# Earlier loads at the end of a gate stage: six weight blocks, the output projection's weights, and twelve input buffers for eight

## Chip, cores and metric

One Trainium2 chip, all 8 cores. Each core runs the same program on its own eighth of the batch and shares nothing with the others but the chip. A time is device microseconds of the slowest core, from its first to its last instruction.

## What is computed

One layer over an input of 8 × 2048 × 1024 in float32: a gated linear attention and a four-step feed-forward block, both from the same normalised input, added to the residuals. Cut from the reference:

```python
xn = _layernorm(x)
# attention: normalises again, 8 heads of 64
q, k, v = heads(xn2 @ Wq), heads(xn2 @ Wk), heads(xn2 @ Wv)
alpha = sigmoid(heads(xn2 @ Wa + ba)); k = k / max(norm(k), 1e-12)
S = alpha[..., None] * S + k[..., None] * v[..., None, :]      # scan over 2048 steps
o = einsum('bhji,bhj->bhi', S, q);  attn = o @ Wo + xn
# feed-forward, ternary weights with a scale for each output
h = silu(tlin(xn, w1)) * tlin(xn, w2)      # 1024 -> 4096
h = gelu(tlin(h, h1)); h = gelu(tlin(h, h2))   # 4096 -> 4096
ffn = tlin(h, w3)                              # 4096 -> 1024
out = x + attn + ffn
```

## The kernel before

A core has one sequence of 2048 tokens and works on it in two passes (`h` = 0 and 1) of 1024 tokens. A pass has three stages.

The **gate stage** computes h = silu(w1)·w2. It has 64 slots `k` on TensorE, two for each of the 32 blocks of 128 outputs (`i = k // 2`). From block 6 (first pass) or 2 (second pass) up to block 27 a block is done with seven products of sub-blocks, P1 to P7 (L1020), for which VectorE makes sums of the weights (`w_sum`, L1392 to L1403); the others are plain products (L979). Between the gate products the slots carry the attention: the projections a, k, q, v up to slot 34, then the scan in slots 39 to 46 (semaphore `pe_o` counts it), and then the output projection with the weights `wo`: one group of four matmuls (L1174) in each of the slots 47 to 62. For each such group j there is a piece of the transposed input, `xf_t`, 128x512 in float32. SyncE loads it (L715), GpSimd adds the normalised input to it (`add_xn`, L804), VectorE adds the projection's result in slot 48 + j (L1557), and SyncE stores it to a scratch tensor `res` (L723).

The **two 4096 x 4096 layers** follow, in steps `g` of 20 products (L1250), whose weights come in eight blocks of 256 KB for each step (a12, a22, ... a21) into 16 buffers `aslot`. The blocks of the first step, g = 0, are loaded in the gate stage. The last stage is w3 (L1258).

GpSimd issues all weight transfers: w1b and w2b of the gate blocks (L784, L786; three pairs of buffers), the projections' weights wp (L793), wo (L881) and aslot (L817). They convert float32 to bfloat16 on the way. Its program is one queue written out by hand: for `i` from 3 to 31 it first waits until block i − 3 is done, issues w1b and w2b of block i, and then does what the `if i == ...` lines name. An instruction that waits holds back all behind it. SyncE's queue is the same for the input pieces and the stores, which are not converted. So the place in these two queues sets the time of every load.

What matters here of GpSimd's loop, before:

```python
if i == 23:
    gp.wait_ge(pe_o, NCH * h + 4)
    gp.dma_start(out=wo[:, :], ...)
if i >= 25:
    add_xn(h, 2 * i - 50)
    add_xn(h, 2 * i - 49)
if i == 24:
    load_a(h, 0, "a12")
    load_a(h, 0, "a22")
```

Of the kernel before, what the change touches and what calls it, by code (L numbers as in the profile page):

```python
# [7 lines left out]
F32 = mybir.dt.float32  # L8
# [5 lines left out]
D = 1024  # L14
# [5 lines left out]
NTT = TH // 512  # L20
NDC = D // 128
NIC = DI // 128
# [7 lines left out]
N_U = NHC * NTT  # L30
N_W = NDC * NTT


# [233 lines left out]
def u_done(h, i):  # L267
    return u_count(h, max(k for k, u in enumerate(U_UNIT[h]) if u[0] == i))


# [42 lines left out]
def build_program():  # L313
# [22 lines left out]
    with ExitStack() as ctx:  # L336
# [203 lines left out]
        top = at10  # L540
        xf_t = [sb(f"xf_t{i}", [128, 512], F32) for i in range(8)]

# [141 lines left out]


        def proj_loads(h, j):
            return 16 * (len(PROJ) // 2 * h + j // 2 + 1)
# [5 lines left out]
        def sync_program(sp):  # L693
# [8 lines left out]
            for h in range(2):  # L702
# [5 lines left out]
                def load_xf(j):  # L708
                    if j == 0:
                        sp.wait_ge(ac_ci, NIC * (h + 1))  # L710
                    elif j == 4:
                        sp.wait_ge(pe_o, NCH * (h + 1))
                    elif j >= 8:
                        sp.wait_ge(res_st[j % 8], 16 * (2 * h + j // 8))
                    sp.dma_start(out=xf_t[j % 8][:, :], in_=rows(xf_d, j // NTT, j % NTT)  # L715
                                 ).then_inc(xf_ld[j % 8], 16)


                for j in range(8):
                    load_xf(j)  # L720
                for j in range(N_W):
                    sp.wait_ge(ve_wo, N_W * h + j + 1)
                    sp.dma_start(out=rows(res_d, j // NTT, j % NTT), in_=xf_t[j % 8][:, :]  # L723
                                 ).then_inc(res_st[j % 8], 16)
                    if 3 <= j and j + 5 < N_W:
                        load_xf(j + 5)
                for j in range(8):
# [42 lines left out]
        def gpsimd_program(gp):  # L770
# [26 lines left out]
            def add_xn(h, j):  # L797
                xt = xf_t[j % 8][:, :]
                gp.wait_ge(xf_ld[j % 8], 16 * (4 * h + j // 8 + 1))
                if h:  # L800
                    gp.wait_ge(ve_xe, NT128)
                else:
                    gp.wait_ge(ac_xe, NT128)
                gp.tensor_tensor(xt, xt, cols(xn, j // NTT, j % NTT), ALU.add).then_inc(gp_xf, 1)  # L804
# [53 lines left out]
            for h in range(2):  # L858
# [13 lines left out]
                for i in range(3, NHC):  # L872
                    load_u(h, i)

                    for j in range(2, len(PROJ)):
                        name, p = PROJ[j - 2]
                        if 2 * i - 4 <= {"a": A_AT, "k": K_AT, "q": Q_AT}[name][p] + 2 < 2 * i - 2:
                            load_proj(h, j)
                    if i == 23:
                        gp.wait_ge(pe_o, NCH * h + 4)  # L880
                        gp.dma_start(out=wo[:, :], in_=wo_d.rearrange("q c o -> q (c o)")).then_inc(wo_ld, 16)  # L881

                    if i >= 25:
                        add_xn(h, 2 * i - 50)
                        add_xn(h, 2 * i - 49)
                    if i == 22:
# [4 lines left out]
                        op.then_inc(gp_pad, 1)  # L891
                    if i == 24:
                        load_a(h, 0, "a12")
                        load_a(h, 0, "a22")
                    if i == 26:
                        load_a(h, 0, "a13")
                        load_a(h, 0, "a11")
                    if i == W_END - 1:
                        load_a(h, 0, "a24")
                        load_a(h, 0, "a23")  # L900
                    if i == W_END + 2:
                        load_a(h, 0, "a21")
                        load_a(h, 0, "a14")
                add_xn(h, N_W - 2)
                add_xn(h, N_W - 1)

                for g in range(N_SP):
# [419 lines left out]
        def vector_program(ve):  # L1327
# [150 lines left out]
            def slots(h):  # L1478
                for k in range(0 if h else EARLY, SLOTS):
# [73 lines left out]
                    if 0 <= j < N_W:  # L1553
                        xt = xf_t[j % 8][:, :]
                        ve.wait_ge(pe_wo, N_W * h + j + 1)
# [893 lines left out]
```

## Time and profile before

| | |
|---|---|
| time, median of 3 runs | 2617.78 us (2348.71, 2617.78, 2701.7) |
| span of the profiled execution, slowest core (core 4) | 2352.1 us |
| spans of the eight cores | 2335.0 to 2352.1 us |
| TensorE busy | 2281.6 us, 97% |
| VectorE, ScalarE, GpSimd busy | 1401.4, 890.0, 413.3 us |
| converting transfers (GpSimd's queue) | 195.08 MB, 61.2% of 16 DMA engines |
| SyncE's transfers | 42.03 MB, 7.1% |

The profiled execution has no time of its own beside its span. Shares are means over the span; the stages have different ones. The gate stage of the first pass ends near 326 us on core 4, that of the second near 1498 us.

### The profile page before, as it was taken

How to read it: one execution, taken by the hardware profiler on the slowest of the kernel's cores; microseconds unless marked ns; L12 is line 12 of the kernel's file. 1: busy time of each engine (PE TensorE's matmuls, PEld its weight loads, DVE VectorE, ACT ScalarE, POOL GpSimd, SP SyncE). 2: the span in 40 equal slices, each digit the busy share in tenths (PEclk: the TensorE clock that was granted, in tenths of full speed). 3: DMA queues.
4: the chain of work that ended last, by engine and by line, in shares of the span. 5: the costliest groups of instructions: out<-in, count | busy, mean ns of one | idle time of the engine just before them, and what ended most of it. 6: DMA issues, size and time to landing. Idle time of an engine off the chain costs nothing.

```text
span 2352.1 us, 44742 instructions; the slowest of 8 cores (2335.0 to 2352.1 us)
## 1 busy us (share of the span) xinstructions
PE 2281.6 (97%) x14398; PEld 1353.1 (58%) x14480; DVE 1401.4 (60%) x2330; ACT 890.0 (38%) x1723; POOL 413.3 (18%) x755
## 2 busy tenths in 40 slices
PE   7999999999999999999999998999999999999999
PEld 3444446666666666665444443466666666666654
DVE  5367875555667555557654777755555665554553
ACT  5787323333333333333437862233333333333310
POOL 2011321111111111110011113121211111211110
PEclk9999999999999999999999999999999999999999
DMA  8455966877776767677963559565757565757585
GB/s 157 56 76 83 172 121 79 96 86 96 88 96 83 94 87 95 85 95 145 208 116 55 83 93 168 97 95 86 99 84 101 83 92 84 100 80 101 80 150 137
DMA packets 121902, 239.98 MB, mean 102 GB/s; under 512 B 13520, under 2 KB 13648, under 8 KB 121168
## 3 DMA queue, kind: packets, MB, share of 16 engines
q0 software_dynamic: 100800, 195.08, 61.2%
q1 hardware_dynamic: 20880, 42.03, 7.1%
q8 instruction: 128, 2.10, 0.4%
q14 instruction: 94, 0.77, 0.1%
HBM read 415.32 MB, written 16.78 MB: 184 GB/s over the span
## 4 chain that ended last, share of the span: by engine, by line
PE 89%; DVE 3%; issue 3%; DMA 3%; ACT 2%; DVEq 0%; ACTq 0%; POOL 0%; SPq 0%; POOLq 0%
PE pZ L1250 28%; PE pX L1250 18%; PE pY L1250 16%; PE pu L1020 9%; PE pu L979 5%; PE pX L1258 4%; PE pG L1072 3%; PE pZ L1258 2%; DMA w2b<-w2t 1%; PE pG L1081 1%; PE pY L1258 1%; DMA w1b<-w1t 1%; PE pH L1174 1%; DMA ring<-w3t 0%; PE pG L1174 0%
## 5 line engine op out<-in xcount | busy, mean ns | idle before, releaser
L1250 PE MATMUL pY<-e,aslot 128*128 128x342 bf16 x1536 | 253.9, 308 | 5.7 <-DVE e L1697 2.6
L817 POOL DMA_DIRECT2D aslot<-h2t x256 | 135.7, 531 | 620.5 <-PE pX L1250 268.8
L1250 PE MATMUL pZ<-e,aslot 128*128 128x342 bf16 x1536 | 243.4, 308 | 0.2 <-issue 0.2
L1250 PE MATMUL pZ<-r1q,aslot 128*128 128x342 bf16 x1536 | 239.0, 307 | 4.3 <-DVE pZ L1824 2.3
L1250 PE MATMUL pZ<-r0q,aslot 128*128 128x342 bf16 x1536 | 239.9, 308 | 0.8 <-DVE s L1800 0.8
L817 POOL DMA_DIRECT2D aslot<-h1t x256 | 136.1, 532 | 591.2 <-PE pX L1250 357.9
L1250 PEld LDWEIGHTS pY<-e,aslot 128*128 128x128 bf16 x1536 | 147.8, 98 | 83.2 <-issue 12.5
L1250 PEld LDWEIGHTS pZ<-r1q,aslot 128*128 128x128 bf16 x1536 | 147.4, 97 | 81.8 <-issue 8.4
L1250 PEld LDWEIGHTS pZ<-r0q,aslot 128*128 128x128 bf16 x1536 | 148.3, 97 | 77.3 <-issue 2.3
L1250 PEld LDWEIGHTS pZ<-e,aslot 128*128 128x128 bf16 x1536 | 148.8, 98 | 74.6 <-issue 1.8
L1250 PE MATMUL pX<-e,aslot 128*128 128x342 bf16 x1024 | 170.2, 309 | 5.5 <-DVE e L1662 3.7
L1250 PE MATMUL pX<-r0q,aslot 128*128 128x342 bf16 x1024 | 169.6, 308 | 1.9 <-DVE e L1682 1.9
L1250 PE MATMUL pX<-r1q,aslot 128*128 128x342 bf16 x1024 | 169.6, 308 | 0.0
L1733 DVE TENSOR_TENSOR aslot<-aslot,aslot 128x1024 bf16<-128x1024 bf16 x64 | 44.3, 692 | 176.6 <-PE pZ L1250 158.0
L1250 PEld LDWEIGHTS pX<-e,aslot 128*128 128x128 bf16 x1024 | 99.9, 98 | 55.8 <-issue 7.3
L2293 ACT ACTIVATE r0q<-s,cv 128x342 bf16<-128x342 f32 x128 | 74.1, 579 | 150.8 <-DVE s L1835 87.5
L1250 PEld LDWEIGHTS pX<-r0q,aslot 128*128 128x128 bf16 x1024 | 98.8, 97 | 52.1 <-issue 3.1
L1250 PEld LDWEIGHTS pX<-r1q,aslot 128*128 128x128 bf16 x1024 | 99.1, 97 | 49.6 <-issue 0.2
L2293 ACT ACTIVATE r1q<-s,cv 128x342 bf16<-128x342 f32 x128 | 74.1, 579 | 133.7 <-DVE s L1835 92.5
L784 POOL DMA_DIRECT2D w1b<-w1t x64 | 35.0, 547 | 470.8 <-PE pu L1020 371.6
L1020 PE MATMUL pu<-tx,w_sum 128*128 128x512 bf16 x373 | 98.6, 383 | 6.7 <-DVE w_sum L1392 3.1
L1020 PE MATMUL pu<-xn,w1b 128*128 128x512 bf16 x378 | 97.9, 379 | 3.8 <-DMA w1b<-w1t 3.5
(231 smaller groups left out, 3683.5 us busy)
## 6 DMA issues: line engine op xcount, KB each, us to landing
aslot<-h1t POOLq DMA_DIRECT2D x256, 256.0 KB, 6.5
aslot<-h2t POOLq DMA_DIRECT2D x256, 256.0 KB, 6.4
w1b<-w1t POOLq DMA_DIRECT2D x64, 256.0 KB, 5.2
w2b<-w2t POOLq DMA_DIRECT2D x64, 256.0 KB, 6.2
ring<-w3t POOLq DMA_DIRECT2D x32, 512.0 KB, 9.6
xin<-x SPq DMA_DIRECT2D x16, 512.0 KB, 9.2
xf_t<-xf SPq DMA_DIRECT2D x32, 256.0 KB, 9.0
res<-xf_t SPq DMA_DIRECT2D x32, 256.0 KB, 7.3
```

The costliest lines, as they stand in the source:

```text
L784: gp.dma_start(out=w1b[i % 3][:, :], in_=w1_d[U_ORDER[i]].rearrange("p c o -> p (c o)")).then_inc(u1_ld[i % 3], 16)
L817: gp.dma_start(out=aslot[s_][:, :], in_=layer_w[st][c + N_PAIR * (int(name[1]) - 1), :, k0:k0 + NQ, :].rearrange("p c o -> p (c o)")).then ...
L979: op = pe.matmul(bank[:, :], wb[:, ic * 128:(ic + 1) * 128], cols(xn, ic, ti), start=(ic == 0), stop=(ic == NDC - 1))
L1020: op = pe.matmul(bank, w[:, ic * 128:(ic + 1) * 128], x[:, ic, :], start=(ic == 0 and name in ("P1", "P5")), stop=True, skip_group_check=True)
L1072: op = pe.matmul(bank[:, :], wp[j % 2][:, ic * 128:(ic + 1) * 128], cols(xn2, ic, ti), start=(ic == 0), stop=(ic == NDC - 1))
L1081: op = pe.matmul(bank[:, :], xn2[:, ic * TH + t * 128: ic * TH + (t + 1) * 128], wv[:, ic * DI:(ic + 1) * DI], start=(ic == 0), stop=(ic = ...
L1174: op = pe.matmul(bank[:, :], wo[:, ic * D + dc * 128: ic * D + (dc + 1) * 128], cols(o_sb, ic, ti), start=(ic == 0), stop=(ic == NIC - 1))
L1250: op = pe.matmul(bank[:, 0:THIRD], w[:, kc * 128:(kc + 1) * 128], b[:, kc, :], start=((name == "16" or name == "8" and g in FIRST) and kc ...
L1258: op = pe.matmul(bank[:, :], w[:, kc * 128:(kc + 1) * 128], operand3(of, kc, kc + 1)[:, 0, :], start=(start and kc == 0), stop=True, skip_ ...
L1733: op = ve.tensor_tensor(a("x3"), a("a12"), a("a22"), ALU.add)
L2293: ac.activation(quarter[1 - st][oc // NQ][:, t0:t0 + THIRD], src, AF.Gelu, scale=layer_scale[st][:, oc:oc + 1]).then_inc(ac_c[name], 1)
```

## The change

Three things are moved, and nothing is added or taken away. On GpSimd's queue six of the eight blocks of the first step of layer 1 are issued at blocks 12 to 17, one in each, instead of two in each of the blocks 24, 26 and 27. wo is issued at block 20 instead of 23; it waits for the last q projection, whose input it overwrites, instead of the fourth scan product. The input pieces have twelve buffers instead of eight: pieces 4 to 7 lie behind wo and are asked for after the last q projection, pieces 8 to 11 after the last scan product, and only 12 to 15 wait for a store, the store of piece j − 12. The additions on GpSimd follow a table `ADD_AT` and run from block 22 to block 31, instead of block 25 to beyond the loop.

```diff
+N_XF = 12
+ADD_AT = (22, 22, 23, 23, 24, 24, 25, 25, 27, 27, 28, 28, 30, 30, 31, 31)
+A_FIRST = (("a12", 12), ("a22", 13), ("a13", 14), ("a11", 15), ("a24", 16), ("a23", 17))
...
-        xf_t = [sb(f"xf_t{i}", [128, 512], F32) for i in range(8)]
+        xf_t = [sb(f"xf_t{i}", [128, 512], F32) for i in range(4)]
+        top = at_xn2 + NIC * D * 2
+        xf_t += [sb(f"xf_t{4 + i}", [128, 512], F32) for i in range(4)]
+        top = at10 + 4 * 512 * 4
+        xf_t += [sb(f"xf_t{8 + i}", [128, 512], F32) for i in range(4)]
...
+        def q_made(h):
+            return N_G * h + G_INDEX["q", NIC - 1, 1] + 1
...
                     elif j == 4:
+                        sp.wait_ge(pe_pj, q_made(h))
+                    elif j == 8:
                         sp.wait_ge(pe_o, NCH * (h + 1))
-                    elif j >= 8:
-                        sp.wait_ge(res_st[j % 8], 16 * (2 * h + j // 8))
+                    elif j >= N_XF:
+                        sp.wait_ge(res_st[j - N_XF], 16 * (2 * h + 1))
+                    if j >= 8:
+                        sp.wait_ge(xf_ld[j % 8], 16 * (4 * h + 1))
...
-                    if 3 <= j and j + 5 < N_W:
-                        load_xf(j + 5)
+                    if 3 <= j and j - 3 + N_XF < N_W:
+                        load_xf(j - 3 + N_XF)
...
-                    if i == 23:
-                        gp.wait_ge(pe_o, NCH * h + 4)
+                    if i == 20:
+                        gp.wait_ge(pe_pj, q_made(h))
                         gp.dma_start(out=wo[:, :], in_=wo_d.rearrange("q c o -> q (c o)")).then_inc(wo_ld, 16)
 
-                    if i >= 25:
-                        add_xn(h, 2 * i - 50)
-                        add_xn(h, 2 * i - 49)
+                    for n, at in enumerate(ADD_AT):
+                        if i == at:
+                            add_xn(h, n)
...
-                    if i == 24:
-                        load_a(h, 0, "a12")
-                        load_a(h, 0, "a22")
...
+                    for name, at in A_FIRST:
+                        if i == at:
+                            load_a(h, 0, name)
```

GpSimd's queue at blocks 12 and 13, where w1b and w2b of a block come first, then a projection's weights. Before:

```order
L784 DMA w1b_106<-w1t 128x1024 [waits pe_wu]
L786 DMA w2b_107<-w2t 128x1024
L793 DMA wp_142<-wa 128x1024 [waits pe_pj]
L784 DMA w1b_108<-w1t 128x1024 [waits pe_wu]
L786 DMA w2b_109<-w2t 128x1024
L793 DMA wp_143<-wa 128x1024 [waits pe_pj]
```

And after:

```order
L802 DMA w1b_106<-w1t 128x1024 [waits pe_wu]
L804 DMA w2b_107<-w2t 128x1024
L811 DMA wp_142<-wa 128x1024 [waits pe_pj]
L835 DMA aslot_92<-h1t 128x1024
L802 DMA w1b_108<-w1t 128x1024 [waits pe_wu]
L804 DMA w2b_109<-w2t 128x1024
L811 DMA wp_143<-wa 128x1024 [waits pe_pj]
L835 DMA aslot_93<-h1t 128x1024
```

Each block now has a fourth transfer, at the end of its row of issues, without a wait of its own.

The same queue from wo at block 23 to the weights of block 26, before:

```order
L881 DMA wo<-wo 128x4096 [waits pe_o]
L784 DMA w1b_106<-w1t 128x1024 [waits pe_wu]
L786 DMA w2b_107<-w2t 128x1024
L817 DMA aslot_92<-h1t 128x1024
L817 DMA aslot_93<-h1t 128x1024
L784 DMA w1b_108<-w1t 128x1024 [waits pe_wu]
L786 DMA w2b_109<-w2t 128x1024
L804 TENSOR_TENSOR xf_t_167<-xf_t_167,xn 128x512 [waits xf_ld0,ac_xe]
L804 TENSOR_TENSOR xf_t_168<-xf_t_168,xn 128x512 [waits xf_ld1,ac_xe]
L784 DMA w1b_110<-w1t 128x1024 [waits pe_wu]
L786 DMA w2b_111<-w2t 128x1024
```

And after, from block 24 to 26:

```order
L802 DMA w1b_106<-w1t 128x1024 [waits pe_wu]
L804 DMA w2b_107<-w2t 128x1024
L822 TENSOR_TENSOR xf_t_171<-xf_t_171,xn 128x512 [waits xf_ld4,ac_xe]
L822 TENSOR_TENSOR xf_t_172<-xf_t_172,xn 128x512 [waits xf_ld5,ac_xe]
L802 DMA w1b_108<-w1t 128x1024 [waits pe_wu]
L804 DMA w2b_109<-w2t 128x1024
L822 TENSOR_TENSOR xf_t_173<-xf_t_173,xn 128x512 [waits xf_ld6,ac_xe]
L822 TENSOR_TENSOR xf_t_174<-xf_t_174,xn 128x512 [waits xf_ld7,ac_xe]
L802 DMA w1b_110<-w1t 128x1024 [waits pe_wu]
L804 DMA w2b_111<-w2t 128x1024
```

wo and both blocks of layer 1 are gone from between the gate weights, and the additions there are those of pieces 4 to 7 instead of 0 and 1.

SyncE's queue from the fourth input piece to the first piece that waits for a store, before (the numbers 167 to 174 are the eight buffers):

```order
L715 DMA xf_t_170<-xf 128x512
L715 DMA xf_t_171<-xf 128x512 [waits pe_o]
L715 DMA xf_t_172<-xf 128x512
L715 DMA xf_t_173<-xf 128x512
L715 DMA xf_t_174<-xf 128x512
L723 DMA res<-xf_t_167 128x512 [waits ve_wo]
L723 DMA res<-xf_t_168 128x512 [waits ve_wo]
L723 DMA res<-xf_t_169 128x512 [waits ve_wo]
L723 DMA res<-xf_t_170 128x512 [waits ve_wo]
L715 DMA xf_t_167<-xf 128x512 [waits res_st0]
```

And after, with twelve buffers, 167 to 178, from the fifth piece on:

```order
L731 DMA xf_t_171<-xf 128x512 [waits pe_pj]
L731 DMA xf_t_172<-xf 128x512
L731 DMA xf_t_173<-xf 128x512
L731 DMA xf_t_174<-xf 128x512
L731 DMA xf_t_175<-xf 128x512 [waits pe_o,xf_ld0]
L731 DMA xf_t_176<-xf 128x512 [waits xf_ld1]
L731 DMA xf_t_177<-xf 128x512 [waits xf_ld2]
L731 DMA xf_t_178<-xf 128x512 [waits xf_ld3]
L741 DMA res<-xf_t_167 128x512 [waits ve_wo]
```

Pieces 4 to 7 now wait for a projection (`pe_pj`), and pieces 8 to 11 stand where 4 to 7 stood.

## Rows read from the trace of the kernel before

**Rows 1.** The page: the chain that ended last, shares of the span by engine

```profile
PE 89%; DVE 3%; issue 3%; DMA 3%; ACT 2%; DVEq 0%; ACTq 0%; POOL 0%; SPq 0%; POOLq 0%
```

**Rows 2.** Spans and mean granted clock of three cores

```profile
core 0: 2342.5 us, clock 0.997
...
core 4: 2352.1 us, clock 0.996
core 5: 2346.9 us, clock 0.996
```

**Rows 3.** Output projection: first and last start on cores 3, 4, 4, 5, 5

```profile
251.03 1.03 PE L1174 MATMUL pG<-o_sb,wo 128*128 128x512 bf16 x4
315.57 1.03 PE L1174 MATMUL pH<-o_sb,wo 128*128 128x512 bf16 x4
...
252.48 1.03 PE L1174 MATMUL pG<-o_sb,wo 128*128 128x512 bf16 x4
321.61 1.03 PE L1174 MATMUL pH<-o_sb,wo 128*128 128x512 bf16 x4
...
1416.14 1.03 PE L1174 MATMUL pG<-o_sb,wo 128*128 128x512 bf16 x4
1491.96 1.03 PE L1174 MATMUL pH<-o_sb,wo 128*128 128x512 bf16 x4
...
252.75 1.03 PE L1174 MATMUL pG<-o_sb,wo 128*128 128x512 bf16 x4
323.46 1.03 PE L1174 MATMUL pH<-o_sb,wo 128*128 128x512 bf16 x4
...
1412.75 1.03 PE L1174 MATMUL pG<-o_sb,wo 128*128 128x512 bf16 x4
1486.79 1.03 PE L1174 MATMUL pH<-o_sb,wo 128*128 128x512 bf16 x4
```

**Rows 4.** TensorE, core 4: start, length, work, idle time before it and its releaser

```profile
264.00 1.02 PE L1020 MATMUL pu<-xn,w1b 128*128 128x512 bf16 x4 [1.86 <-DMA w1b<-w1t]
267.42 1.48 PE L1020 MATMUL pu<-tx,w_sum 128*128 128x512 bf16 x3 [2.40 <-DVE w_sum L1395]
...
1427.47 1.02 PE L1020 MATMUL pu<-xn,w1b 128*128 128x512 bf16 x4 [1.67 <-DMA w1b<-w1t]
...
1458.87 2.72 PE L979 MATMUL pu<-xn,w1b 128*128 128x512 bf16 x6 [3.79 <-DMA w1b<-w1t]
```

**Rows 5.** Stretches, core 4, last core 3: ..., granted clock, DMA share, GB/s

```profile
180.00:240.00 60.00, 56.36 (x390) 26.71 (x397) 45.23 (x85) 40.43 (x62) 8.74 (x20) 1.00 0.57 84
240.00:320.00 80.00, 75.22 (x395) 33.82 (x402) 66.64 (x100) 23.98 (x40) 31.24 (x40) 0.98 0.95 178
1280.00:1350.00 70.00, 69.45 (x353) 31.66 (x359) 48.07 (x93) 58.20 (x81) 11.45 (x21) 1.00 0.47 77
1400.00:1480.00 80.00, 71.88 (x384) 31.78 (x391) 60.93 (x92) 24.23 (x40) 30.16 (x40) 0.94 1.00 168
...
240.00:320.00 80.00, 79.00 (x404) 35.32 (x402) 70.25 (x104) 24.27 (x40) 31.68 (x40) 1.00 0.91 179
```

**Rows 6.** DMA queues and landing of w1b, 1400 to 1480, then 1280 to 1350

```profile
q0 software_dynamic: 3764, 7.66, 69.4%
q1 hardware_dynamic: 3144, 5.74, 30.1%
...
w1b<-w1t POOLq DMA_DIRECT2D x8, 256.0 KB, 10.5
...
w1b<-w1t POOLq DMA_DIRECT2D x7, 256.0 KB, 4.2
```

**Rows 7.** Core 4: additions on GpSimd, VectorE's block sum beside and without them

```profile
251.68 2.28 POOL L804 TENSOR_TENSOR xf_t<-xf_t,xn 128x512 f32<-128x512 f32 x2
...
252.57 1.68 DVE L1392 TENSOR_TENSOR w_sum<-w2b 128x512 bf16<-128x512 bf16 x1
...
1429.70 0.43 DVE L1392 TENSOR_TENSOR w_sum<-w2b 128x512 bf16<-128x512 bf16 x1 [2.82 <-DMA w2b<-w2t]
```

More of the change, by code:

```diff
@@ L711, in load_xf @@
                     elif j == 4:
+                        sp.wait_ge(pe_pj, q_made(h))
+                    elif j == 8:
                         sp.wait_ge(pe_o, NCH * (h + 1))
-                    elif j >= 8:
-                        sp.wait_ge(res_st[j % 8], 16 * (2 * h + j // 8))
-                    sp.dma_start(out=xf_t[j % 8][:, :], in_=rows(xf_d, j // NTT, j % NTT)
+                    elif j >= N_XF:
+                        sp.wait_ge(res_st[j - N_XF], 16 * (2 * h + 1))
+                    if j >= 8:
+                        sp.wait_ge(xf_ld[j % 8], 16 * (4 * h + 1))
+                    sp.dma_start(out=xf_t[j % N_XF][:, :], in_=rows(xf_d, j // NTT, j % NTT)
                                  ).then_inc(xf_ld[j % 8], 16)
-                for j in range(8):
+                for j in range(N_XF):
                     load_xf(j)
@@ L722, in sync_program @@
                     sp.wait_ge(ve_wo, N_W * h + j + 1)
-                    sp.dma_start(out=rows(res_d, j // NTT, j % NTT), in_=xf_t[j % 8][:, :]
+                    if j >= 8:
+                        sp.wait_ge(res_st[j % 8], 16 * (2 * h + 1))
+                    sp.dma_start(out=rows(res_d, j // NTT, j % NTT), in_=xf_t[j % N_XF][:, :]
                                  ).then_inc(res_st[j % 8], 16)
-                    if 3 <= j and j + 5 < N_W:
-                        load_xf(j + 5)
+                    if 3 <= j and j - 3 + N_XF < N_W:
+                        load_xf(j - 3 + N_XF)
                 for j in range(8):
@@ L797, in add_xn @@
             def add_xn(h, j):
-                xt = xf_t[j % 8][:, :]
+                xt = xf_t[j % N_XF][:, :]
                 gp.wait_ge(xf_ld[j % 8], 16 * (4 * h + j // 8 + 1))
@@ L891, in gpsimd_program @@
                         op.then_inc(gp_pad, 1)
-                    if i == 24:
-                        load_a(h, 0, "a12")
-                        load_a(h, 0, "a22")
[L895 to L900, printed above, removed]
+                    for name, at in A_FIRST:
+                        if i == at:
+                            load_a(h, 0, name)
                     if i == W_END + 2:
@@ L903, in gpsimd_program @@
                         load_a(h, 0, "a14")
-                add_xn(h, N_W - 2)
-                add_xn(h, N_W - 1)
                 for g in range(N_SP):
@@ L1553, in slots @@
                     if 0 <= j < N_W:
-                        xt = xf_t[j % 8][:, :]
+                        xt = xf_t[j % N_XF][:, :]
                         ve.wait_ge(pe_wo, N_W * h + j + 1)
```

## Prediction

> **What bounds the kernel now.** I read the shares of the chain that ended last first, then the spans of the cores, then, for the stretch that the change edits, the starts of the output projection's groups on TensorE, and last the DMA shares. TensorE carries 89% of the chain [rows 1], so time can only come out of the places where TensorE stands still. The time is that of the slowest core: core 4 with 2352.1 us, ahead of core 5 with 2346.9 and core 0 with 2342.5 [rows 2].
>
> The output projection puts one group of four matmuls (L1174) into each of the last 16 slots of the gate stage, so the distance from its first to its last start measures the stretch from slot 47 to slot 62 in either pass. On core 3 in the first pass it is 315.57 − 251.03 = 64.54 us, the shortest that I found on any core, and my figure for a stretch without stalls. Core 4 takes 321.61 − 252.48 = 69.13 us in the first pass and 1491.96 − 1416.14 = 75.82 us in the second, core 5 takes 70.71 and 74.04 [rows 3]. The work is the same in all of them. So core 4 loses 4.6 + 11.3 = 15.9 us, and core 5 loses 6.2 + 9.5 = 15.7 us.
>
> What TensorE waits for there are the gate weights: w1b itself (1.86 us in the first pass, 1.67 and 3.79 us in the second) or VectorE's block sum w_sum, which stands still for w2b (2.40 us in the first) [rows 4]. The rest of the 15.9 us is the clock: the granted clock is 0.98 over 240 to 320 us and 0.94 over 1400 to 1480 us, against 1.00 from 1280 to 1350 us; 0.06 of 80 us is 4.8 us [rows 5]. TensorE had stood still just before each of these dips, so I take them to go with the waits.
>
> Why the weights are late: the 16 DMA engines of core 4 are 0.95 busy from 240 to 320 us and 1.00 busy from 1400 to 1480 us, while from 1280 to 1350 us, in the same gate stage, they are 0.47 busy [rows 5]. w1b lands 4.2 us after its issue there and 10.5 us after it in the crowded stretch [rows 6]. That the edge is sharp is seen on core 3, which with a share of 0.91 in the first pass loses nothing that can be seen [rows 3, 5].
>
> **The change part by part.** Work is neither added nor removed: the same 757 instructions on GpSimd and the same DMAs on SyncE, in another order.
>
> Six 256 KB blocks of layer 1 (a12, a22, a13, a11, a24, a23) leave blocks 24 to 27 and go one by one behind the weights of blocks 12 to 17. wo (1024 KB) goes from block 23 to block 20. Of the transposed input, pieces 4 to 7 no longer wait for the last scan product but for the last q projection, twelve slots earlier, and pieces 8 to 11, which waited for stores of the same buffers, now come at the place where 4 to 7 were. So in the crowded stretch the number of input pieces falls from 12 to 8, that is by 4 × 256 KB.
>
> The price in DMA time, from the second pass on core 4: the GpSimd queue moves 7.66 MB in 69.4% of 80 us, 55.5 us, and the SyncE queue 5.74 MB in 30.1%, 24.1 us [rows 6]. Leaving are 6 × 0.262 + 1.049 = 2.62 MB of the first, worth 19.0 us, and 1.05 MB of the second, worth 4.4 us. What stays is 79.6 − 23.4 = 56.2 us. Without its 11.3 us of stall the stretch is 68.7 us long, so the share becomes 0.82; the same sum in the first pass (0.95 of 80 us less 23.4, over 75.4 us) gives 0.70. Both are under the 0.91 at which core 3 lost nothing. So I take the stalls away: between nothing and 15.9 us on core 4, and of that 13, since the share is a mean and bursts stay (input pieces 8 to 11 still arrive together with the weights of block 26, and every slot still sends a store). The 2.9 us that I leave are about one wait of the size seen, 1.67 to 3.79 us [rows 4].
>
> The two queues' shares, 69.4% and 30.1%, add up to the whole of the engines [rows 6], so the packets of either queue take time from the other. The Trainium skill states that as a rule (DMA: Bandwidth & Descriptors, Issuing engines are not separate DMA queues): transfers run on the same 16 engines and interleave whichever engine started them. By it the SyncE pieces count, as in the sum above; were the queues apart, only the 19.0 us would help the weights and the share would be 60.6 of 68.7 us, 0.88, still under 0.91 but with little room.
>
> What the moved loads cost where they go: blocks 12 to 17 each get 0.262 MB more, 1.9 us at the price above, beside some 10 us of block (7 issues of w1b in 70 us [rows 6]). The share there goes from 0.47 to about 0.63. From 180 to 240 us it is 0.57 [rows 5], 34 us of 60; wo adds 7.6 us, the four input pieces 4.4 us and the last early block 1.9 us: 48 of 60, 0.80. That covers them: TensorE does not wait for a transfer at such a share in any row that I read, and the queue order puts each new block behind the weights and the projection weights of its own slot, so the next weights find some 8 us to drain it. I take 0 us. The bound from above is 1.9 us for each of six blocks in two passes, 23 us, if nothing hid them. GpSimd's issues themselves last half a microsecond each on an engine that waits for TensorE most of the time: 0.
>
> The new wait of wo on the q projections is met when block 20 comes (q ends at slot 34, the issue follows slot 36). On SyncE's queue nothing stands between the early input pieces and the stores but the wait for the last scan product, and that one was there before. The new waits of the stores of pieces 8 to 15 are for stores issued eight slots before: 0.
>
> The 16 additions on GpSimd start three blocks earlier (block 22 for 25). In exchange no addition waits for a late piece at the end. VectorE does not start on them earlier than it did: its use of piece j stays in slot 48 + j.
>
> **Sum.** Core 4: 2352.1 − 13 = 2339.1 us. Core 5: 2346.9 − 13 = 2334 us. Core 0 would be at 2342.5 if it gained nothing, but it runs the same stretches. So the slowest core ends near 2339 us, 0.55% below the profiled execution. For the profiled execution alone I would give 2328 to 2356 us: full removal, and 8 us (0.3%) for the difference between executions, at one end; none of it removed and 4 us of new waits at the other.
>
> The three runs shown are 2348.71, 2617.78 and 2701.7 us. The span stands beside the lowest; the median is 11% above it, and no step of the trace says at which of these levels the next median falls. I carry the ratio 2339.1/2352.1 over to the median, which gives 2603 us, and keep the level of the profiled execution in the range. About 2% is what a measurement of this kernel can tell from no change.
>
> **Rivals.** (A) The stall is one of bursts, not of the mean share. For it: w26 is issued at the moment at which four input pieces start, and that stays so. Then the waits at block 26 (1.86 + 2.40 us, and 1.67 us in the second pass, with their clock) stay and only the second-pass one at block 28 goes: gain about 6 us, 2346 us in the profile's terms, 2611 on the median. Against it: before, wo and two blocks stood in the GpSimd queue ahead of w26, and they are gone. Chance 0.2.
>
> (B) The additions meet VectorE. A block sum of 128x512 takes 0.43 us alone and 1.68 us beside a pair of additions [rows 7], 1.25 us more. Three pairs in each pass now fall into blocks 19 to 21 of TensorE, where VectorE also carries the scan's state from slot to slot: at most 6 × 1.25 = 7.5 us are given back, 2346.6 us, or 2612 on the median. Against it: the same pairs leave the later slots, where the rows show the same lengthening. Chance 0.08. The Trainium skill has this as an exclusive lock (SBUF — State Buffer, Who interferes with whom): the one that starts second of VectorE and GpSimd is blocked until the first ends. The row of 1.68 us agrees, as GpSimd's pair had begun 0.9 us before.
>
> (C) Slower: the early blocks push the weights of blocks 12 to 20 past their slack. Then 23 us are paid, and with 15.9 gained the kernel is 7 us slower, 2359 us, or 2626 on the median. It decides from the point at which w1b lands later than about 10 us there, against 4.2 us now. Chance 0.05.
>
> (D) Nothing moves in effect, since the loads were hidden or HBM and not the engines is what crowds: 2352 us, 2618 on the median. For it: the eight cores run in step and their reads fall together. Chance 0.07. The forecast keeps 0.6.
>
> **Chances and range.** All cases lie within 2% of the kernel before. Same 0.92, and 0.04 on each side for what three runs that differ by 15% can feign. The range on record must hold the median of runs that lie at 2349 or at 2618 to 2702 us: 2330 to 2695 us. The likeliest case's own range at the level of the median is 2590 to 2622 us.
>
> **What the profile of the changed kernel should show.** The distance between the first and the last group of the output projection falls to 64 to 67 us in both passes on every core; the DMA share falls to 0.8 or less in the first pass and 0.85 in the second, and rises to 0.6 in blocks 12 to 17; the waits of the gate matmuls for w1b and w_sum in these stretches fall under 2 us each; the granted clock stays at 1.00 there. No wait of GpSimd for an input piece is left. I would be wrong if the distance stays above 70 us with the share down (A), if w_sum is waited for in slots 42 to 46 (B), or if w1b is waited for in slots 24 to 42 (C).

## Result, and the profile after

| us | before | changed |
|---|---|---|
| lowest | 2348.71 | 2338.98 |
| median, all executions (their number) | 2582.36 (7) | 2341.51 (7) |
| ratio to before, without the long executions | | 0.9965, 95% [0.9953, 0.9977] |
| profiled execution, slowest core | 2352.1 (core 4) | 2341.0 (core 7) |

The changed kernel is 0.35% faster, 8.2 us by the ratio and 11.1 us between the two profiled executions. In some executions of either kernel the cores of one die show a lower granted clock and the time is 2 to 17% longer; the ratio leaves those out, and the two medians of the table differ mostly by how many of them each had. The other five executions of the changed kernel took 2338.98 to 2342.78 us.

The page's chain by engine, and the spans of the cores (us, mean granted clock), answering to [rows 1, 2]:

```profile
PE 91%; DVE 3%; issue 2%; DMA 2%; ACT 1%; DVEq 0%; ACTq 0%; POOL 0%; SPq 0%; POOLq 0%
```

```profile
core 0: 2328.7 us, clock 0.999
core 1: 2340.4 us, clock 0.998
...
core 4: 2335.4 us, clock 0.998
core 5: 2327.5 us, clock 1.000
...
core 7: 2341.0 us, clock 0.998
```

Cores 4 and 5, the slowest before, are 16.7 and 19.4 us shorter. But core 1 is 5.4 us and core 7 is 0.8 us longer than before (2335.0 and 2340.2 us), and these two now set the time.

First and last group of the output projection (start, length, work), answering to [rows 3]: core 4 in both passes, then core 7 in both.

```profile
253.40 1.03 PE L1183 MATMUL pG<-o_sb,wo 128*128 128x512 bf16 x4
324.27 1.03 PE L1183 MATMUL pH<-o_sb,wo 128*128 128x512 bf16 x4
...
1411.44 1.03 PE L1183 MATMUL pG<-o_sb,wo 128*128 128x512 bf16 x4
1475.30 1.03 PE L1183 MATMUL pH<-o_sb,wo 128*128 128x512 bf16 x4
```

```profile
254.21 1.03 PE L1183 MATMUL pG<-o_sb,wo 128*128 128x512 bf16 x4
326.91 1.03 PE L1183 MATMUL pH<-o_sb,wo 128*128 128x512 bf16 x4
...
1415.72 1.03 PE L1183 MATMUL pG<-o_sb,wo 128*128 128x512 bf16 x4
1480.94 1.03 PE L1183 MATMUL pH<-o_sb,wo 128*128 128x512 bf16 x4
```

The second pass is nearly clean: 63.86 us on core 4 for 75.82, 63.84 to 63.94 us on seven cores and 65.22 us on core 7. The first pass is not: core 4 takes 70.87 us for 69.13, core 7 takes 72.70 us for 67.16. These starts cut a core's span into five parts:

| us | to first group | pass 1 stretch | between | pass 2 stretch | rest | span |
|---|---|---|---|---|---|---|
| before, core 4 | 252.48 | 69.13 | 1094.53 | 75.82 | 860.14 | 2352.1 |
| before, core 5 | 252.75 | 70.71 | 1089.29 | 74.04 | 860.11 | 2346.9 |
| before, core 7 | 252.07 | 67.16 | 1087.76 | 73.22 | 859.99 | 2340.2 |
| after, core 4 | 253.40 | 70.87 | 1087.17 | 63.86 | 860.10 | 2335.4 |
| after, core 6 | 253.13 | 64.04 | 1086.33 | 63.84 | 860.16 | 2327.5 |
| after, core 7 | 254.21 | 72.70 | 1088.81 | 65.22 | 860.06 | 2341.0 |

From the slowest core before to the slowest after: +1.7 up to the first group, +3.6 in the first stretch, −5.7 between the passes, −10.6 in the second stretch, −0.1 after it: −11.1 us.

What core 7 waits for in the first pass, answering to [rows 4] (TensorE, with idle time before the group and its releaser in brackets):

```profile
262.85 1.03 PE L1029 MATMUL pu<-tx,w2b 128*128 128x512 bf16 x4
...
265.86 1.02 PE L1029 MATMUL pu<-xn,w1b 128*128 128x512 bf16 x4 [1.99 <-DMA w1b<-w1t]
...
271.66 1.86 PE L1029 MATMUL pu<-tx,w_sum 128*128 128x512 bf16 x4 [4.77 <-DVE w_sum L1401]
```

```profile
270.98 0.43 DVE L1401 TENSOR_TENSOR w_sum<-w2b 128x512 bf16<-128x512 bf16 x1 [6.74 <-DMA w2b<-w2t]
```

Both weights are late, as before; VectorE's sum takes 0.43 us but has stood 6.74 us for w2b. They are the weights of block 25: w1b of that block is the transfer that is issued at 252.33 us, and it lands 13.4 us later, just as TensorE goes on at 265.86. GpSimd's next work in its queue, from 253.44 us on, is the fourth pair of additions, which the table `ADD_AT` puts behind the weights of block 25. The prediction and the texts put on record ahead of the runs call it block 26, one too many; below it has its right number. The distance between the third and the fourth group of the projection, around the start of this block, is 3.70 us on a core that loses nothing. It is 11.33 us on core 7, 11.72 on core 1, 8.85 on core 4 and 6.63 on core 3. Core 7 loses 7.6 of its 8.9 us there.

The stretches, answering to [rows 5] (start:end, length; busy us of TensorE, its weight loads, VectorE, ScalarE, GpSimd; granted clock, DMA share, GB/s), core 7:

```profile
180.00:240.00 60.00, 57.25 (x398) 26.71 (x397) 45.47 (x80) 41.75 (x64) 13.98 (x25) 1.00 0.78 125
240.00:320.00 80.00, 73.12 (x387) 32.53 (x385) 64.63 (x97) 23.68 (x40) 23.39 (x30) 0.96 0.70 134
...
270.00:275.00 5.00, 3.34 (x8) 1.20 (x9) 3.73 (x8) 0.58 (x1) 0.00 (x0) 0.50 0.12 17
...
1280.00:1350.00 70.00, 69.94 (x360) 31.73 (x358) 48.06 (x94) 58.61 (x82) 14.59 (x27) 1.00 0.63 97
1400.00:1480.00 80.00, 78.28 (x441) 35.74 (x441) 71.03 (x107) 26.12 (x43) 25.03 (x32) 1.00 0.71 141
```

The share has fallen to 0.70 and 0.71, and risen to 0.63 where the blocks went, with TensorE 69.94 of 70 us busy there. On core 4, for which the prediction reckoned it, it is 0.75 and 0.73. Right after the wait of 4.77 us the granted clock is 0.50, the lower of TensorE's two levels (1.2 GHz): part of the loss.

Queues and landing of w1b (packets, MB, share; KB each, us from issue to landing), core 7, 1400 to 1480, then 1280 to 1350 us, answering to [rows 6]:

```profile
q0 software_dynamic: 2845, 5.17, 41.9%
q1 hardware_dynamic: 3272, 5.98, 28.1%
...
w1b<-w1t POOLq DMA_DIRECT2D x8, 256.0 KB, 7.1
...
w1b<-w1t POOLq DMA_DIRECT2D x7, 256.0 KB, 5.1
```

GpSimd's queue moves 5.17 MB for the 7.66 of core 4 before, and w1b lands after 7.1 us for 10.5. From 1280 to 1350 us it lands 0.9 us later than before, and TensorE is not held up by it.

The burst in the first pass on core 7: the queues' work from 252 to 258 us with the issues in it (same columns), and the issues of GpSimd's and SyncE's queues around it:

```profile
q1 hardware_dynamic: 380, 0.71, 73.9%
...
xf_t<-xf SPq DMA_DIRECT2D x2, 256.0 KB, 9.3
...
w1b<-w1t POOLq DMA_DIRECT2D x1, 256.0 KB, 13.4
w2b<-w2t POOLq DMA_DIRECT2D x1, 256.0 KB, 18.0
```

```profile
252.33 0.57 POOL L802 DMA_DIRECT2D w1b<-w1t  x1 [4.49 <-PE pu L1029]
252.90 0.54 POOL L804 DMA_DIRECT2D w2b<-w2t  x1
...
250.96 1.75 SPq L731 DMA_DIRECT2D xf_t<-xf  x4
```

The weights of block 25 are issued at 252.33 and 252.90 us; the four input pieces 8 to 11, released by the last scan product, are issued from 250.96 to 252.33 us. In the 6 us GpSimd's queue has no line at all: none of its packets ran, and the first came 5.83 us after the issue, while SyncE's burst held 73.9% of the engines. w2b took 18.0 us to land. That silence alone isn't what sets core 7 apart: on core 0, which loses nothing, it lasts 5.18 us, and w2b lands after 10.9. What differs is the speed of the burst. The queues' work in the 2 us from the issue of w1b on, core 6, which loses 0.2 us, then core 7, the other core of the pair:

```profile
q1 hardware_dynamic: 222, 0.41, 81.1%
...
q1 hardware_dynamic: 101, 0.20, 73.5%
```

Nearly the same share of the engines moves half the bytes on core 7. This is the mechanism that the experiments had to pin down.

### The profile page after: what moved, and what is told of

Its sections match the earlier page's. It is cut to its first block, busy times and chain, and to the rows that moved or that the text cites. A ratio compares the mean times of both kernels' runs of the same rounds, so it can differ in the third digit from the quotient of the medians.

```text
span 2341.0 us, 44850 instructions; the slowest of 8 cores (2326.5 to 2341.0 us)
## 1 busy us (share of the span) xinstructions
PE 2279.8 (97%) x14480; PEld 1352.4 (58%) x14480; DVE 1405.7 (60%) x2330; ACT 889.6 (38%) x1723; POOL 411.6 (18%) x755
## 4 chain that ended last, share of the span: by engine, by line
PE 91%; DVE 3%; issue 2%; DMA 2%; ACT 1%; DVEq 0%; ACTq 0%; POOL 0%; SPq 0%; POOLq 0%
PE pZ L1259 28%; PE pX L1259 18%; PE pY L1259 16%; PE pu L1029 10%; PE pu L988 5%; PE pX L1267 4%; PE pG L1081 3%; PE pZ L1267 2%; DMA w2b<-w2t 1%; PE pG L1090 1%; PE pY L1267 1%; PE pH L1183 1%; PE pG L1183 0%; DMA ring<-w3t 0%; PE pT_xn L938 0%
```

## Experiments

Two theories at the start. **Mean**: the gate weights are late because the DMA engines are full on average; the six blocks, wo and the input pieces each matter by their bytes. **Burst**: what is left is one collision, four input pieces with the weights of block 25, and bytes elsewhere don't matter. In a stretch the loss is its length less that of a clean core, 63.84 us (64.59 in kernels with the additions of before; the last section says why).

### 1. The six blocks alone

```diff
 # kernel before
+A_FIRST = (("a12", 12), ("a22", 13), ("a13", 14), ("a11", 15), ("a24", 16), ("a23", 17))
-                    if i == 24: ...   if i == 26: ...   if i == W_END - 1: ...
+                    for name, at in A_FIRST:
+                        if i == at:
+                            load_a(h, 0, name)
```

> The kernel before with only the six blocks of layer 1 moved to blocks 12 to 17. If the queue of converting transfers is what made the gate weights late, these 1.57 MB of the 2.62 MB are most of it: the second-pass stretch of the output projection falls from 72 to 76 us to 64 to 67 us, and the first pass stays at 64 to 71 us; about 2343 us. If all three parts are needed, the second pass stays over 70 us and the time at 2349 us.

Measured: 2337.29 and 2339.98 us, ratio 0.9957 [0.9937, 0.9977]. The second pass takes 64.58 to 64.60 us on all cores; the first still up to 70.90 (core 4), with the waits of [rows 4]:

```profile
263.73 1.02 PE L1016 MATMUL pu<-xn,w1b 128*128 128x512 bf16 x4 [2.14 <-DMA w1b<-w1t]
...
267.33 1.49 PE L1016 MATMUL pu<-tx,w_sum 128*128 128x512 bf16 x3 [2.58 <-DVE w_sum L1391]
```

The six blocks alone gain as much as the whole change. What else is changed adds nothing that can be measured.

### 2. The changed kernel with the six blocks back

```diff
 # changed kernel
-                    for name, at in A_FIRST:
-                        if i == at:
-                            load_a(h, 0, name)
+                    if i == 24: ...   if i == 26: ...   if i == W_END - 1: ...
```

> The changed kernel with the six blocks back at blocks 24, 26 and 27; wo early and twelve buffers stay. If the blocks carry the gain: second pass 70 us or more again, 2348 us. If wo and the input pieces carry it: second pass under 66 us and 2342 us.

Measured: 2353.8 to 2358.7 us, ratio 1.0028 [1.0013, 1.0042]. First pass up to 78.58 us, second up to 70.93, and slower than the 2348 us expected. Without the blocks, wo and the twelve buffers make the kernel slower than before: in the first pass the loss grows from 6 to 15 us. Why it grows was not tried. It is not the mean share: on core 3 this is 0.88 from 240 to 320 us, under the 0.91 at which the same core lost nothing before, and the core loses 14.7 us. The blocks' move is worth 1.0028 − 0.9965, 0.6%, or 15 us, here.

### 3. The changed kernel with wo at block 23

```diff
 # changed kernel
-                    if i == 20:
+                    if i == 23:
                         gp.wait_ge(pe_pj, q_made(h))
```

> The changed kernel with wo back at block 23. If the first-pass stall at block 26 is a matter of what stands in the converting queue, wo there makes it longer by some us on every core, 2346 us. If it is the four input pieces alone, the wo that was issued 17 us earlier changes nothing, 2341 us, first pass up to 72 us as in the changed kernel.

Measured: 2338.9 to 2343.1 us, ratio 0.9969 [0.9956, 0.9981], that of the changed kernel. The first pass takes up to 71.45 us, the second 63.84 to 64.61. One megabyte moved by three blocks, 7.6 us of DMA time by the prediction's price, changes nothing. On core 7 wo is issued at 236.66 us and lands after 11.3, before the burst; so this run shows that its place doesn't matter, and not what a load just ahead of block 25 would do.

### 4. The burst spread out

```diff
 # changed kernel
-                for j in range(N_XF):
+                for j in range(9):
                     load_xf(j)
...
-                    if 3 <= j and j - 3 + N_XF < N_W:
-                        load_xf(j - 3 + N_XF)
+                    if j + 9 < N_W:
+                        load_xf(j + 9)
```

> The changed kernel with input pieces 8 to 15 asked for one at a time: piece 8 after the last scan product, piece 9 + j behind the store of piece j. The burst theory: the weights of block 26 meet one piece instead of four, the first-pass stretch falls from up to 72.7 us to under 66 us on every core, and the slowest core ends near 2332 us. The rival, that the eight cores in step crowd HBM in the first pass whatever the order: the stretch stays near 68 to 72 us on half of the cores, 2340 us.

Measured: 2337.05 and 2340.93 us, beside 2346.7 to 2353.2 of the kernel before; two executions, and no ratio. Around block 25 the distance is 3.70 us on all cores in both passes: this wait is gone. Others come in its place, on core 0:

```profile
272.83 1.02 PE L1029 MATMUL pu<-tx,w_sum 128*128 128x512 bf16 x4 [1.59 <-DVE w_sum L1401]
...
292.57 1.02 PE L1029 MATMUL pu<-tx,w2b 128*128 128x512 bf16 x4 [1.40 <-DMA w2b<-w2t]
```

One piece at a time now goes out behind every store, and the first-pass stretch is up to 68.65 us, above the 66 expected; the slowest core is not at 2332 us but at 2335.4. The burst causes the wait at block 25; what makes the later waits, the spread pieces or something else, was not tried.

### 5. The burst read from SBUF

Pieces 8 to 11 are copied from the normalised input in SBUF instead of being read from the input in HBM, so these four pieces of the output are not the reference's.

```diff
 # changed kernel
-                    sp.dma_start(out=xf_t[j % N_XF][:, :], in_=rows(xf_d, j // NTT, j % NTT)
-                                 ).then_inc(xf_ld[j % 8], 16)
+                    src = xn[:, (j - 8) * TH:(j - 7) * TH].bitcast(F32) if 8 <= j < N_XF else rows(xf_d, j // NTT, j % NTT)
+                    sp.dma_start(out=xf_t[j % N_XF][:, :], in_=src).then_inc(xf_ld[j % 8], 16)
```

> The changed kernel, but input pieces 8 to 11 are copied from the normalised input in SBUF instead of read from HBM; the output is therefore not the reference's. The 16 DMA engines carry the same bytes at the same moment, HBM four pieces less. If the engines' time is what the weights of block 26 wait for, the first-pass stretch keeps its 68 to 72.7 us on half of the cores and the time is 2341 us. If the reads of two cores meet in HBM, the four pieces are through in some 3 us, the stretch falls under 65 us on all cores, and the slowest core ends near 2331 us.

Measured: 2334.5 to 2336.95 us, ratio 0.9951 [0.9935, 0.9967]. Around block 25 the distance is 3.70 us on all cores in both passes. The first-pass stretch is 63.83 to 66.48 us, over the 65 expected on three cores, and the slowest core is at 2335.4 us and not at 2331. The same 6 us of the burst, core 3:

```profile
q0 software_dynamic: 226, 0.43, 49.1%
q1 hardware_dynamic: 372, 0.67, 31.3%
...
xf_t<-xn SPq DMA_DIRECT2D x2, 256.0 KB, 6.9
...
w1b<-w1t POOLq DMA_DIRECT2D x1, 256.0 KB, 5.8
w2b<-w2t POOLq DMA_DIRECT2D x1, 256.0 KB, 7.5
```

As many packets and bytes of SyncE's queue (372 and 0.67 MB for 380 and 0.71) take 31.3% of the engines instead of 73.9%, GpSimd's queue gets 226 packets instead of none, and w2b lands after 7.5 us instead of 18.0. So neither the place in the queues, nor the writes to SBUF, nor the number of bytes that the 16 engines carry is enough to hold the weights up: once the pieces are no longer read from HBM, the wait is gone.

### 6. Piece 8 behind the weights of block 26

```diff
 # changed kernel
                         sp.wait_ge(pe_o, NCH * (h + 1))
+                        sp.wait_ge(u1_ld[26 % 3], u_loads(h, 26))
+                        sp.wait_ge(u2_ld[26 % 3], u_loads(h, 26))
```

> The changed kernel, but input pieces 8 to 11 wait until the weights of block 26 have landed; the burst stays one of four. If the order of the two decides, the 8 to 12 us interval after the third group falls to 3.7 us in the first pass, and some of the wait comes back one block later (weights of block 27), 2 to 4 us; slowest core 2335 us. If HBM is crowded whatever the order, the interval stays above 6 us on half of the cores, 2341 us.

Measured: 2341.1 to 2347.7 us, ratio 0.9991 [0.998, 1.0001]. The edit waits for the weights one block behind those that the burst had hit. So the burst moves by some 16 us, to 266.71 to 268.08 us on core 3. Around block 25 the distance is 3.70 us on all cores, and the wait stands at block 27, whose weights are issued at 268.08 us, core 3:

```profile
284.43 1.02 PE L1031 MATMUL pu<-xn,w1b 128*128 128x512 bf16 x4 [3.89 <-DMA w1b<-w1t]
...
288.19 1.87 PE L1031 MATMUL pu<-tx,w_sum 128*128 128x512 bf16 x4 [2.73 <-DVE w_sum L1403]
```

The four pieces now meet the weights of block 27: the first pass takes up to 73.13 us, and the second up to 70.23, where the changed kernel lost 1.4 us at most. The burst costs at this place too, and more; putting it off like this is no remedy.

### 7. Before, with the six blocks and the pieces spread

```diff
 # kernel before, with the edit of 1, eight buffers
-                for j in range(8):
+                for j in range(5):
                     load_xf(j)
...
-                    if 3 <= j and j + 5 < N_W:
+                    if j + 5 < N_W:
                         load_xf(j + 5)
```

> The kernel before with two changes alone: the six blocks at blocks 12 to 17, and pieces 5 to 15 each behind the store of piece j - 5 with the eight buffers of before; wo stays at block 23 and nothing is asked for earlier. If early blocks and spread pieces are all that helps, 2335 us and both stretches under 68 us. If the pieces 4 to 7 and wo had to leave the crowded stretch too, small waits stay in many slots of the first pass and the time is 2340 us.

Measured: 2335.3 to 2340.45 us, ratio 0.996 [0.9944, 0.9976]; first pass up to 66.40 us, second 64.58 to 64.61. As fast as the changed kernel, with eight buffers and wo where it was.

### 8. A burst of two pieces

```diff
 # changed kernel
-                for j in range(N_XF):
+                for j in range(10):
                     load_xf(j)
...
-                    if 3 <= j and j - 3 + N_XF < N_W:
-                        load_xf(j - 3 + N_XF)
+                    if j + 10 < N_W:
+                        load_xf(j + 10)
```

> The changed kernel with two input pieces, 8 and 9, behind the last scan product, and each further piece behind the store of piece j - 10. By the burst theory the wait at block 26 lies between that of four pieces (up to 8 us more than a free interval) and that of one (none): 0 to 2 us, and the slowest core ends near 2335 us. If the wait is not a matter of the pieces, the interval after the third group stays at 8 to 12 us on half of the cores.

Measured: 2335.6 to 2339.8 us, ratio 0.9957 [0.9941, 0.9973]; 63.83 to 65.13 us in the first pass, 63.84 to 64.43 in the second. The 6 us of the burst, core 3:

```profile
q1 hardware_dynamic: 276, 0.51, 56.7%
q0 software_dynamic: 51, 0.10, 10.2%
...
xf_t<-xf SPq DMA_DIRECT2D x2, 256.0 KB, 6.4
...
w1b<-w1t POOLq DMA_DIRECT2D x1, 256.0 KB, 6.8
w2b<-w2t POOLq DMA_DIRECT2D x1, 256.0 KB, 7.9
```

The two pieces land after 6.4 us and w2b after 7.9. Both stretches are clean here but for up to 1.3 us. The median, 2336.31 us, is 5.2 us below the one that the changed kernel had, but it was measured at another time, so both kernels were run again together.

### 9 and 10. The changed kernel and the burst of two again, side by side

No edit; the kernels are those of the result and of 8.

> The changed kernel once more, beside the burst of two on the same chip: 2341 us, 0.9965 of the kernel before, the first-pass wait at block 26 on the later core of a pair.

> The burst of two once more: if its gain over the changed kernel is real, 2336 us and 4 to 5 us under the changed kernel of the same chip, both stretches under 65 us on nearly all cores. If the lower time was chance, the two are within 2 us.

Measured: the changed kernel 2337.49 to 2339.17 us and one execution of 2363.96, ratio 0.9974 [0.9942, 1.0007]; the burst of two 2336.5 to 2341.0 us, ratio 0.9956 [0.9942, 0.9971]. Without the long executions the medians are 2338.5 and 2338.0 us: no difference that can be told. The stretches repeat what they showed: the changed kernel has 69.68 to 70.69 us on three cores in the first pass, the burst of two 63.85 to 64.86 on seven, and once, on core 6, 70.63 us with the wait at block 28. That one shows why the gain is not safe: one late block on one of eight cores and it is gone.

### 11. The burst of two with the six blocks back

```diff
 # kernel of 8
-                    for name, at in A_FIRST:
-                        if i == at:
-                            load_a(h, 0, name)
+                    if i == 24: ...   if i == 26: ...   if i == W_END - 1: ...
```

> The burst of two with the six blocks of layer 1 back at blocks 24, 26 and 27. If both causes are separate, the burst of two takes the block 26 wait away here too but the wait for the weights of block 28, where the blocks stand ahead in the queue, stays: 66 to 72 us in both passes, 2343 us, between the changed kernel and before. If the spread alone is enough, 2337 us.

Measured: 2356.55 to 2357.16 us, ratio 1.0029 [1.0009, 1.0049]; first pass 71.11 to 76.53 us, second 66.05 to 73.69. The late weights are now those of blocks 27 and 28, before each of which two blocks of layer 1 stand in GpSimd's queue, core 3:

```profile
285.37 1.87 PE L1035 MATMUL pu<-tx,w_sum 128*128 128x512 bf16 x4 [3.51 <-DVE w_sum L1407]
...
298.06 3.15 PE L994 MATMUL pu<-xn,w1b 128*128 128x512 bf16 x8 [4.20 <-DMA w1b<-w1t]
```

The blocks make a loss of their own, with the burst cut to two pieces, at other gate blocks than the burst did.

### 12. The spread alone

```diff
 # kernel before, without the edit of 1
-                for j in range(8):
+                for j in range(5):
                     load_xf(j)
...
-                    if 3 <= j and j + 5 < N_W:
+                    if j + 5 < N_W:
                         load_xf(j + 5)
```

> The kernel before with nothing but the spread of the input pieces: pieces 5 to 15 each behind the store of piece j - 5, in its eight buffers. If the six blocks are what the second pass suffers from, the second-pass stretch stays at 68 us or more and the time is 2345 us. If the burst of four was the whole matter, both stretches fall under 67 us and the time is 2338 us.

Measured: 2345.8 to 2356.3 us, ratio 1.0001 [0.9989, 1.0013]; first pass up to 73.12 us, second up to 77.49. Against 7 this is the six blocks again, 0.4%. The distance around block 25 is 4.41 us on all cores in both passes, the clean figure of this kernel, where the kernel before has up to 9.24 in the first pass and 10.10 in the second: that wait is gone here too. Yet the time stays, for others take its place while the six blocks are in the stretch.

## Why the prediction was right or wrong

**The place and the cause in the second pass: right.** The gate weights were late in the crowded stretch because six blocks stood in GpSimd's queue with them. Experiments 1, 2 and 11 show it from both sides: with the blocks moved the second pass is clean but for 1.4 us on one core, with them back it costs up to 7 (2) or 10 us (11) and the kernel is 0.6% slower. The forecast of 64 to 67 us holds there on all cores, but for 0.2 us at its lower end (63.84 to 65.22).

**The DMA shares: right in direction and roughly in size.** On core 4, for which they were reckoned, 0.70 was forecast for the first pass and 0.75 measured, 0.82 and 0.73 for the second; on core 7 they are 0.70 and 0.71. In the early blocks it is 0.6 and 0.63 (core 7), from 180 to 240 us 0.80 and 0.78. The page counts 755 instructions on GpSimd in either kernel, for the 757 of the prediction; nothing hangs on it.

**The moved loads at no cost in blocks 12 to 20: right.** TensorE is 69.94 of 70 us busy from 1280 to 1350 us on core 7, and w1b lands after 5.1 us. Rival C needed about 10.

**The term of 13 of 15.9 us: wrong, and with it the rule on which it stood.** The step said that a share under 0.91 leaves no stall because core 3 had none at 0.91, and that some 2.9 us would stay. On the slowest core 10.2 us stay: 72.70 − 63.84 = 8.9 us in the first pass, at a share of 0.70, and 1.4 us in the second (8.8 us in all by the prediction's own 64.54). The forecast of 64 to 67 us failed on cores 1, 3, 4 and 7 in the first pass, the one of waits under 2 us with 4.77 us on core 7, and the one of a clock at 1.00 with 0.96. What the runs showed in its place is rival A: the four pieces that are released together with the issue of block 25. The prediction named that burst and took the wait there as cured because wo and two blocks had gone from ahead of it. But wo was not in the way. On core 4 before it was issued at 235.88 us, and the weights of block 25 at 250.61. The time of wo from issue to landing there:

```profile
DMA to landing us min/median/max: 13.1/13.1/13.1
```

It had landed at 249.0 us, ahead of that issue. With the two blocks gone and the burst left, the first pass still takes up to 70.90 us (1), for 70.71 before, while a smaller burst (8), the same burst from SBUF (5) or a single piece (4) each bring the distance at block 25 to 3.70 us. That a mean over 80 us is no measure of a collision of 10 us is what the step missed.

Rival A itself gave 2346 us. Its mechanism holds in the first pass; in the second the same burst, in the same order, costs 1.4 us on one core and nothing on the others. The cores of a pair give a hint why. Starts are counted from each core's own first instruction; that the cores of a pair begin together is assumed, the traces don't show it. In the first pass the first groups of cores 0/1, 2/3, 4/5 and 6/7 start 0.4, 2.3, 1.2 and 1.1 us apart, and in each pair it is the core that starts later that loses (1, 3, 4, 7). The same holds in all 24 pairs of the first pass of the six profiles with a burst of four at block 25 (before, after, 1, 2, 3 and the changed kernel of 9): 0.2 to 3.3 us apart, the later core loses 0.5 to 8.7 us more than the other. Were the cores paired 0/2 and 1/3, or 0/3 and 1/2, on each die, it would hold in 11 or 19 of 24. The order says who loses, and not how much: 0.4 us apart cost 8.5 us once and 1.4 another time. In the second pass of the changed kernel the same pairs are 11.9, 6.8, 7.9 and 12.2 us apart, and only core 7 loses more than 0.1 us. So two bursts close together hurt, and one alone hardly does. How close is open: 3.3 us apart cost nothing in the second pass of 1, while with the burst behind block 26 (6) the second pass has pairs 5.7 to 6.7 us apart, and again the later core of each loses, 2.9 to 6.4 us.

The Trainium skill (HBM Reference, Specifications (TRN2)) says that the two cores of an HBM domain share its bandwidth; the pattern of the pairs, and the cure by reading from SBUF (5), agree. In the first 2 us, too, it is the later core of each pair whose pieces move less, 0.07 to 0.20 MB against 0.41 to 0.49. That it is the shared HBM of a pair is an inference from these: no run set the cores of a pair apart in the first pass.

So rival D was wrong in its result, since the time moved, and may have had half of the reason: it named HBM and the cores in step.

**The sum for the slowest core: wrong in its parts.** It took 13 us off core 4. Core 4 became 16.7 us shorter: 12.0 us in the second stretch, where up to 11.3 were forecast, and 7.4 between the passes, where the prediction had no term, less 1.7 us that the first stretch took longer, where up to 4.6 were to be gained, and 0.9 ahead of it. What core 4 lost between the passes before is not accounted for (from 325 to 345 us the granted clock was 0.91 before, on core 6 it was 1.00); no experiment was made on that part, and why core 4 was the one to have them is open. That part varies from core to core, 1086.4 to 1094.5 us before, 1086.3 to 1090.6 after and 1086.4 to 1093.2 when the same changed kernel was profiled again (9), so these 7.4 us look like chance and not like an effect of the change. The sum also kept core 4 as the one that sets the time. Cores 1 and 7, which gained 8.8 and 8.0 us in the second pass, lost 7.6 and 5.5 us more in the first, and became the slowest.

**The level, 2603 us: wrong.** The step carried the ratio over to the median of the three runs shown. The sum at the profile's own level, 2339.1 us, is 2.4 us below the median measured, 2341.51, and 1.9 below the profiled 2341.0. That nearness is luck: the sum is of core 4, while the time is now set by cores 1 and 7, and the 5.7 us gained between the passes, for which it had no term, stand in for stalls that stayed. The range on record, 2330 to 2695 us, holds the median because it was drawn over both levels; the likeliest case's own range, 2590 to 2622 us, does not. The ratio forecast, 0.9945, lies below the interval [0.9953, 0.9977]: 13 us of gain against 8.2. The sign and "within 2%" held.

**Rival B, the additions beside VectorE: not seen as a loss.** No stall for w_sum of over 0.1 us appears in slots 42 to 46. The contention itself is there, and the change gains by it: at block 26 the new table has no additions, which makes the clean stretch 0.75 us shorter (last section).

**The two queues and the engines: not as simple as the step said.** It priced both queues' bytes alike. In the burst on core 7 SyncE's pieces held 73.9% of the engines and GpSimd's queue had no packet for 6 us. The rule of the Trainium skill that the prediction weighed (DMA: Bandwidth & Descriptors, Issuing engines are not separate DMA queues) holds in that the one queue's transfers delay the other's; that they interleave does not show in these 6 us, but in the next 6, with 263 packets of GpSimd's queue and 282 of SyncE's.

## What to carry to other kernels

Look at what is issued in the same few microseconds as a load that is needed next, and not at the mean share of the DMA engines: weights landed 18 us after their issue in a stretch with a share of 0.70, and TensorE lost nothing on another core at 0.91. Loads that are needed only much later belong where their queue has room, and not among urgent ones; this was all of the gain here. When a change frees the slowest core, work out the others too: the time is the next core's, and seven clean cores are worth nothing beside one with a late block. And count blocks and slots in the trace before naming the transfer that is late: the one here was block 25's, and an experiment was aimed one block behind it.

## What the runs showed of the hardware

- **A burst on one queue can shut out the other.** With four pieces of 256 KB read from HBM by SyncE's queue, issued in the 1.4 us ahead of a weight load on GpSimd's, the first packet of the load ran 3.5 to 5.9 us after its issue on the eight cores (first pass), and w2b landed after 9.1 to 18.4 us. On the cores read for it, it landed after 7.9 us with two pieces and after 7.5 with four from SBUF.
- **The loser is the later core of a pair**, with 0.2 to 3.3 us between the two starts, each counted from its own core's first instruction (24 of 24 pairs in the first pass). The order changes from execution to execution, and with it the core that loses: cores 1, 3, 4 and 7 in the profile after, cores 1, 5 and 6 above all when the same kernel was profiled again (9).
- **A clean stretch got 0.75 us shorter**, 64.59 to 63.84 us, on every core that loses nothing. The distance around block 25 falls from 4.41 to 3.70 us. The traces show why: GpSimd's additions of block 26 ran beside a long VectorE instruction just ahead of the block sum, and the table `ADD_AT` has none at block 26. Core 5, second pass, experiment 1 (additions beside it) and then the changed kernel (none):

```profile
1411.58 2.30 POOL L806 TENSOR_TENSOR xf_t<-xf_t,xn 128x512 f32<-128x512 f32 x2
1413.04 2.29 DVE L1642 TENSOR_TENSOR r0q<-r0q 128x2736 bf16<-128x2736 bf16 x1
...
1412.04 1.57 DVE L1655 TENSOR_TENSOR r0q<-r0q 128x2736 bf16<-128x2736 bf16 x1
```

  The instruction takes 2.29 us beside the additions and 1.57 without them; TensorE then waits 0.81 us for the sum in the first and less than 0.3 in the second. Where wo stands makes no difference (3).
- **A wait of 4.77 us costs more than itself.** In the 5 us around its end the granted clock on core 7 was 0.50. The distance at block 25 is 7.6 us longer than on a clean core, the two waits in it are 6.8 us.
